# Attention pooling on eight cores: a small load issued later, one constant moved to the first load, two GpSimd steps exchanged

## The chip, the cores and the metric

The kernel runs on one Trainium2 chip, on all 8 cores, each with a share of the batch and no exchange between them. The time is the device time in microseconds (us) of the slowest core. The kernel before has a median of 52.24 us over three runs (52.06 to 52.31).

## The reference, cut to what matters

For each of 512 batch rows there are 200 tokens of width 128 (`x`), one candidate vector `c` of width 128, and a mask:

```python
att_input = concatenate([x, c, x * c], axis=-1)      # 512 x 200 x 384
h = att_input @ W1 + b1                              # hidden width 128
h = where(h >= 0, h, a * h)                          # a is one slope
scores = h @ W2 + b2
weights = softmax(where(mask, scores, -inf))         # over the 200 tokens
y = einsum('bt,btd->bd', weights, x)
```

W1 has three blocks of 128 rows: `w1a` meets x, `w1b` meets c, `w1c` meets x * c.

## The kernel before, in words

A core has 64 batch rows. `x` lies with D on the partitions, 200 tokens a row. For each row the kernel builds an own weight matrix w_eff = w1a + w1c * c (128 x 128), so that the hidden layer of a row is one product w_eff with x of the row (`hidden`, L497). VectorE builds it for some quads of 4 rows in one instruction a row (L356, w1a read from PSUM, where ScalarE has copied it, L329), GpSimd for the others in two instructions a quad (L248 multiply, L252 add). GpSimd has quads 2, 4, 6, 7, 9, 10, 11, 13, 14, 15 in this order. The part that is alike for all tokens of a row, w1b times c plus b1, is a bias: one product for all rows (`bias_of_rows`, L512), moved to SBUF by ScalarE (L332) and then used in every relu (L298).

The leaky slope is split: a*h + (1-a)*relu(h). The linear part is a product of x with columns that come from W2, the slope and W1 (`wx`, L441, then `x_weights`, L364). The relu part uses `relu_weights` (L265), which needs w2 and a*w2 (`w2_lin`, L261). Scores come from L539 and L549 in groups of 16, 16, 16, 12 and 4 rows; softmax and the weighted sums follow on ScalarE, VectorE and TensorE (L311, L372, L380 to L402, L571, L602).

Data arrives in these DMAs. ScalarE's queue issues, in this order: `first` (w1a, w1c, the candidates; L325), `w2_row` (512 bytes; L326), `second` (w1b, b1, w2, the slope a, b2 and small constants; L327). SyncE's queue issues x in twelve pieces of 1, 1, 2, 2, 2, 4, 4, 4, 4, 8, 16, 16 rows (L220), with the mask ahead of row 16 (L218), and then a second copy of the last rows by tokens (L223). Each piece has its own semaphore.

Every engine follows an order written out by hand. TensorE's begins: ten warm-up products (L610), rows 0 and 1, the product of w2's row (L508), rows 2 and 3, rows 4 and 5, the bias (L512, which waits for `second`), rows 6 and 7, half of the first group's x products (L539), rows 8 to 15, the rows' constants (L520), the rest of the first group's scores, and so on. VectorE's begins: quads 0 and 1, a wait for `second` and for the product of w2's row, the two products for `wx` (L441), the first columns (L364), quad 3, a wait for the bias, its copies (L450), quad 5.

Of the kernel before, what the change touches and what calls it, by code (L numbers as in the profile page):

```python
# [6 lines left out]
BATCH, TOKENS, D, H = 512, 200, 128, 128  # L7
ROWS = BATCH // CORES
P = 128
# [3 lines left out]
PLACES = 4  # L13
# [38 lines left out]
POOL_QUADS = [2, 4, 6, 7, 9, 10, 11, 13, 14, 15]  # L52
# [3 lines left out]
LEAST_MAX = -1e38  # L56


FIRST = {"w1a": H, "w1c": H, "cand": ROWS}
SECOND = {"w1b": H, "b1": 1, "w2": 1, "a": 1, "b2": 1, "place": PLACES, "less_high": 1,  # L60
          "less_middle": 1, "pick": BLOCK_ROWS}


# [13 lines left out]
def build(nc, x_in, x_tok_in, first_in, second_in, w2_row_in, mask_in, out, out_turned):  # L77
# [3 lines left out]
    with ExitStack() as ctx:  # L81
# [11 lines left out]
        second = sb("second", [P, SECOND_COLS])  # L93
# [40 lines left out]
        def of(name):  # L134
            for tile, at in ((first, FIRST_AT), (second, SECOND_AT)):
                if name in at:
                    return tile[:, at[name]]
# [43 lines left out]
        def summed_ps(k, r):  # L181
# [7 lines left out]
        first_loaded, second_loaded, w2_row_loaded, mask_loaded = (  # L189
            sem("first_loaded"), sem("second_loaded"), sem("w2_row_loaded"), sem("mask_loaded"))  # L190
# [44 lines left out]
        @block.gpsimd  # L235
        def _(pool):
            def mask_low_for(j):
                nc.gpsimd.tensor_scalar(mask_low[:, j, :], mask[:, j, :], -MASKED, MASKED, ALU.mult,
                                        ALU.add).then_inc(mask_scaled, 1)

            def mask_add_for(j):
                pool.wait_ge(mask_scaled, j + 1)
                nc.gpsimd.tensor_scalar(mask_add[:, j, :], mask_low[:, j, :], 1.0, row_const[:, j:j + 1], ALU.mult,  # L243
                                        ALU.add).then_inc(mask_ready, 1)

            def build_w(quad):
                rows, i = slice(quad * QUAD, (quad + 1) * QUAD), POOL_QUADS.index(quad)
                nc.gpsimd.tensor_tensor(w_eff[:, rows, :], of("w1c").unsqueeze(1).to_broadcast([P, QUAD, H]),  # L248
                                        of("cand")[:, rows].unsqueeze(2).to_broadcast([P, QUAD, H]),
                                        ALU.mult).then_inc(pool_scaled, 1)  # L250
                pool.wait_ge(pool_scaled, i + 1)
                nc.gpsimd.tensor_tensor(w_eff[:, rows, :], w_eff[:, rows, :],  # L252
                                        of("w1a").unsqueeze(1).to_broadcast([P, QUAD, H]),
                                        ALU.add).then_inc(pool_built, 1)

            nc.gpsimd.memset(x_weights[:, :], 0.0).then_inc(columns_zeroed, 1)
            nc.gpsimd.memset(relu_weights[:, :], 0.0).then_inc(columns_zeroed, 1)
            pool.wait_ge(first_loaded, 16)
            build_w(POOL_QUADS[0])
            pool.wait_ge(second_loaded, 16)  # L260
            nc.gpsimd.tensor_tensor(w2_lin[:, :], of("w2"), of("a"), ALU.mult).then_inc(w2_scaled, 1)  # L261
            pool.wait_ge(w2_scaled, 1)
            pool.wait_ge(columns_zeroed, 2)
            own = relu_weights[:, :].rearrange("p (r s) -> p r s", s=USED + 1)[:, :, 0:USED:PLACES]
            nc.gpsimd.tensor_tensor(own, of("w2").unsqueeze(2).to_broadcast([P, PLACES, PARTS]),  # L265
                                    w2_lin[:, :].unsqueeze(2).to_broadcast([P, PLACES, PARTS]), ALU.subtract
                                    ).then_inc(w2_placed, 1)
            build_w(POOL_QUADS[1])
            build_w(POOL_QUADS[2])
            pool.wait_ge(mask_loaded, 16)  # L270
            mask_low_for(0)
            pool.wait_ge(const_ready, 1)
            mask_add_for(0)
            build_w(POOL_QUADS[3])
            pool.wait_ge(parts_ready, 1)
            build_w(POOL_QUADS[4])
            mask_low_for(1)
            mask_add_for(1)
            build_w(POOL_QUADS[5])
            build_w(POOL_QUADS[6])  # L280
            pool.wait_ge(parts_ready, 2)
            mask_low_for(2)
            mask_add_for(2)
            build_w(POOL_QUADS[7])
            mask_low_for(3)
            mask_add_for(3)
            build_w(POOL_QUADS[8])
            pool.wait_ge(parts_ready, 3)
            build_w(POOL_QUADS[9])


        @block.scalar
        def _(act):
            def relus(quad):
                for pair in range(quad * QUAD_PAIRS, (quad + 1) * QUAD_PAIRS):
                    act.wait_ge(h_ready, pair + 1)
                    for row in range(pair * PAIR, (pair + 1) * PAIR):
                        done = nc.scalar.activation(relu[:, row, :],  # L298
                                                    hidden_of(row), ACT.Relu,
                                                    bias=bias[:, row:row + 1])  # L300
                    done.then_inc(relu_ready, 1)

            def exps_of(k):
                act.wait_ge(max_ready, k + 1)
                if k >= 2:
                    if k - 2 < SPREAD_GROUPS:
                        act.wait_ge(parts_ready, k - 1)
                    else:
                        act.wait_ge(turned_summed, k - 1 - SPREAD_GROUPS)
                if k < SPREAD_GROUPS:  # L310
                    nc.scalar.activation(exps[:, k % 2, 0:TOKENS], neg_score[:, k % 2, :], ACT.Exp, scale=-1.0,  # L311
                                         bias=neg_max[:, k % 2:k % 2 + 1], accum_out=exps[:, k % 2, TOKENS:W_HALF]
                                         ).then_inc(exp_ready, 1)
                else:
                    nc.scalar.activation(exps[:, k % 2, 0:TOKENS], neg_score[:, k % 2, :], ACT.Exp, scale=-1.0,  # L315
                                         bias=neg_max[:, k % 2:k % 2 + 1]).then_inc(exp_ready, 1)

            def scale_rows(k, quads):
                for r in quads:
                    slot = slots_of(k).start + r  # L320
                    act.wait_ge(inv_ready, slot + 1)
                    nc.scalar.activation(y_turned[:, slot, :], summed_ps(k, r)[:, 0:D], ACT.Copy,
                                         scale=inv_turned[:, slot:slot + 1]).then_inc(rows_scaled[k], 1)

            act.dma_start(first[:, :], first_in).then_inc(first_loaded, 16)  # L325
            act.dma_start(w2_row[:, :], w2_row_in).then_inc(w2_row_loaded, 16)  # L326
            act.dma_start(second[:, :], second_in).then_inc(second_loaded, 16)  # L327
            act.wait_ge(first_loaded, 16)
            nc.scalar.copy(w1a_ps, of("w1a")).then_inc(w1a_copied, 1)  # L329
            act.wait_ge(second_loaded, 16)  # L330
            act.wait_ge(bias_summed, 1)
            nc.scalar.activation(bias[:, 0:ROWS], bias_ps, ACT.Identity, bias=of("b1")).then_inc(bias_ready, 1)  # L332
            act.wait_ge(bias_ready, 1)
            for quad in range(0, 4):
                relus(quad)
            exps_of(0)
            for quad in range(4, 8):
                relus(quad)
            exps_of(1)
            for quad in range(8, 12):  # L340
                relus(quad)
            exps_of(2)
            relus(12)
            relus(13)
            relus(14)
            exps_of(3)
            relus(15)
            exps_of(4)
            scale_rows(3, range(GROUP_QUADS[3]))
# [3 lines left out]
        def _(dve):  # L353
            def build_w(quad):
                for row in range(quad * QUAD, (quad + 1) * QUAD):
                    nc.vector.scalar_tensor_tensor(w_eff[:, row, :], of("w1c"), of("cand")[:, row:row + 1], w1a_ps,  # L356
                                                   ALU.mult, ALU.add).then_inc(built, 1)
# [77 lines left out]
            dve.wait_ge(w1a_copied, 1)  # L435
            build_w(0)
            build_w(1)
            dve.wait_ge(second_loaded, 16)
            dve.wait_ge(w2_row_summed, 1)
            for i, part in enumerate(("w1a", "w1c")):  # L440
                nc.vector.tensor_tensor_reduce(wx_product[:, i, :], w2_row_ps, of(part), scale=of("a"), scalar=0.0,  # L441
# [13 lines left out]
                dot_weights_of(j)  # L455
            build_w(8)
            dve.wait_ge(const_summed, 1)
            nc.vector.tensor_scalar(row_const[:, :], const_ps, of("b2"), None, ALU.add).then_inc(const_ready, 1)  # L458
            build_w(12)
            for k in range(SPREAD_GROUPS):  # L460
# [242 lines left out]
```

## Time and profile before

| | |
|---|---|
| median of three runs | 52.24 us |
| profiled execution | 51.94 us |
| its longest span, core 1 | 50.2 us |
| spans of the eight cores | 49.6 to 50.2 us |
| PE, POOL, DVE, ACT busy on core 1 | 91%, 55%, 62%, 53% |
| DMA | 8.83 MB, mean 176 GB/s |

A span runs from a core's first to its last instruction; the profiled time is 1.7 us more than the longest one. PE is TensorE, DVE is VectorE, ACT is ScalarE, POOL is GpSimd, SP is SyncE; a q behind a name is the engine's own sequencer, which issues DMAs. The granted clock of TensorE is 0.985 to 1.000 of full speed on all cores.

### The profile page before, as it was taken

How to read it: one execution, taken by the hardware profiler on the slowest of the kernel's cores; microseconds unless marked ns; L12 is line 12 of the kernel's file. 1: busy time of each engine (PE TensorE's matmuls, PEld its weight loads, DVE VectorE, ACT ScalarE, POOL GpSimd, SP SyncE). 2: the span in 40 equal slices, each digit the busy share in tenths (PEclk: the TensorE clock that was granted, in tenths of full speed). 3: DMA queues.
4: the chain of work that ended last, by engine and by line, in shares of the span. 5: the costliest groups of instructions: out<-in, count | busy, mean ns of one | idle time of the engine just before them, and what ended most of it. 6: DMA issues, size and time to landing. Idle time of an engine off the chain costs nothing.

```text
span 50.2 us, 1498 instructions; the slowest of 8 cores (49.6 to 50.2 us)
## 1 busy us (share of the span) xinstructions
PE 45.6 (91%) x550; PEld 33.7 (67%) x550; DVE 31.3 (62%) x167; ACT 26.6 (53%) x78; POOL 27.5 (55%) x36
## 2 busy tenths in 40 slices
PE   2999939999999999999999999999999999999700
PEld 1334719869875996976679699565988666578400
DVE  3006907999996362967956099497435936975520
ACT  0272000499990599795019969800896913837300
POOL 5208907999609939999991899993059300000000
PEclk9999999999999999999999999999999999999999
DMA  0399699899999999999997888884000000000000
GB/s 0 67 289 64 187 293 277 278 267 320 342 362 403 322 340 347 327 343 316 320 251 156 197 205 215 180 208 100 21 0 0 0 0 0 13 0 0 19 5 2
DMA packets 2770, 8.83 MB, mean 176 GB/s; under 512 B 419, under 2 KB 1452, under 8 KB 2508
## 3 DMA queue, kind: packets, MB, share of 16 engines
q1 hardware_dynamic: 2474, 8.50, 58.2%
q10 hardware_dynamic: 290, 0.24, 2.2%
q8 instruction: 4, 0.07, 0.5%
q14 instruction: 2, 0.02, 0.1%
HBM read 8.71 MB, written 0.03 MB: 174 GB/s over the span
## 4 chain that ended last, share of the span: by engine, by line
PE 79%; DMA 12%; SPq 2%; DVE 1%; issue 1%; DVEq 0%
PE h_bank L497 42%; PE s_bank L539 12%; DMA x<-x_in 12%; PE s_bank L549 11%; PE w_banks L571 4%; PE w_banks L497 3%; PE h_bank L602 2%; PE h_bank L584 2%; SPq L220 2%; PE s_bank L602 1%; PE w_banks L602 1%; DVE y_turned L427 1%; PE w_banks L520 1%; DVE turned L410 0%; PE s_bank L512 0%
## 5 line engine op out<-in xcount | busy, mean ns | idle before, releaser
L497 PE MATMUL h_bank<-x,w_eff 128*128 128x200 f32 x120 | 23.0, 342 | 0.9 <-DMA x<-x_in 0.9
L497 PEld LDWEIGHTS h_bank<-x,w_eff 128*128 128x128 f32 x120 | 20.5, 193 | 3.1 <-issue 2.0
L298 ACT ACTIVATE relu<-h_bank,bias 128x200 f32<-128x200 f32 x60 | 20.5, 438 | 1.5 <-PE h_bank L497 1.4
L402 DVE CUSTOM_DVE_ANT_0 product<-w_banks,x 128x200 f32<-128x200 f32 x48 | 13.9, 354 | 0.0
L248 POOL TENSOR_TENSOR w_eff<-first 128x512 f32<-128x512 f32 x10 | 10.4, 1040 | 5.7 <-DVE parts L383 3.4
L252 POOL TENSOR_TENSOR w_eff<-w_eff,first 128x512 f32<-128x512 f32 x10 | 12.8, 1276 | 0.8
L356 DVE SCALAR_TENSOR_TENSOR w_eff<-first,w_banks 128x128 f32<-128x128 f32 x24 | 6.6, 336 | 2.9 <-ACT w_banks L329 2.9
L539 PE MATMUL s_bank<-x,x_weights 128*12 128x200 f32 x128 | 6.6, 334 | 0.0
L549 PE MATMUL s_bank<-relu,relu_weights 128*12 128x200 f32 x128 | 6.3, 333 | 0.0
L311 ACT ACTIVATE exps<-neg_score,neg_max 128x200 f32<-128x200 f32 x3 | 1.4, 463 | 7.7 <-DVE neg_max L372 7.7
L610 PE MATMUL h_bank<-zeros 128*128 128x512 bf16 x10 | 4.4, 631 | 0.9 <-DVE zeros L430 0.9
L549 PEld LDWEIGHTS s_bank<-relu,relu_weights 128*12 128x12 f32 x128 | 3.6, 93 | 1.7
L390 DVE RECIPROCAL inv_total<-w_banks 128x8 f32<-128x8 f32 x6 | 1.2, 207 | 5.4 <-PE w_banks L571 5.4
L539 PEld LDWEIGHTS s_bank<-x,x_weights 128*12 128x12 f32 x128 | 3.0, 92 | 2.3 <-issue 1.1
L402 DVE DVE_READ_ACCUMULATOR2_ANT weighted<- 128x1 f32 x48 | 4.0, 83 | 0.0
L372 DVE CUSTOM_DVE_ANT_0 neg_score<-s_bank,mask_add 128x200 f32<-128x200 f32 x5 | 1.8, 367 | 3.0 <-issue 2.0
L610 PEld LDWEIGHTS h_bank<-zeros 128*128 128x128 bf16 x10 | 1.3, 143 | 3.1 <-issue 2.2
L332 ACT ACTIVATE bias<-s_bank,second 128x64 f32<-128x64 f32 x1 | 0.3, 316 | 5.4 <-PE s_bank L512 5.4
L243 POOL TENSOR_SCALAR mask_add<-mask_low,row_const 128x200 f32<-128x200 f32 x4 | 1.7, 432 | 1.8 <-DVE row_const L458 1.5
L315 ACT ACTIVATE exps<-neg_score,neg_max 128x200 f32<-128x200 f32 x2 | 0.9, 464 | 3.1 <-DVE neg_max L372 3.1
L380 DVE SCALAR_TENSOR_TENSOR less<-exps,second 128x201 f32<-128x201 bf16 x3 | 1.3, 439 | 1.9 <-ACT exps L311 1.9
L329 ACT ACT_TABLE_LOAD x1 | 1.3, 1283 | 2.2 <-issue 2.2
(50 smaller groups left out, 28.9 us busy)
## 6 DMA issues: line engine op xcount, KB each, us to landing
x<-x_in SPq DMA_DIRECT2D x2, 1600.0 KB, 17.6
x_tok<-x_tok_in SPq DMA_DIRECT2D x2, 884.0 KB
x<-x_in SPq DMA_DIRECT2D x4, 400.0 KB, 8.3
x<-x_in SPq DMA_DIRECT2D x1, 800.0 KB, 10.4
x<-x_in SPq DMA_DIRECT2D x3, 200.0 KB, 5.9
x<-x_in SPq DMA_DIRECT2D x2, 100.0 KB, 2.9
first<-first_in ACTq DMA_DIRECT2D x1, 160.0 KB, 3.1
mask<-mask_in SPq DMA_DIRECT2D x1, 100.0 KB, 8.3
```

The costliest lines, as they stand in the source:

```text
L248: nc.gpsimd.tensor_tensor(w_eff[:, rows, :], of("w1c").unsqueeze(1).to_broadcast([P, QUAD, H]), of("cand")[:, rows].unsqueeze(2).to_broadc ...
L252: nc.gpsimd.tensor_tensor(w_eff[:, rows, :], w_eff[:, rows, :], of("w1a").unsqueeze(1).to_broadcast([P, QUAD, H]), ALU.add).then_inc(pool_ ...
L298: done = nc.scalar.activation(relu[:, row, :], hidden_of(row), ACT.Relu, bias=bias[:, row:row + 1])
L356: nc.vector.scalar_tensor_tensor(w_eff[:, row, :], of("w1c"), of("cand")[:, row:row + 1], w1a_ps, ALU.mult, ALU.add).then_inc(built, 1)
L372: nc.vector.tensor_tensor_reduce(neg_score[:, k % 2, :], s_bank[:, 0:TOKENS], mask_add[:, block_of(k), :], scale=-1.0, scalar=-LEAST_MAX, ...
L402: done = nc.vector.tensor_tensor_reduce(product[:, r * QUAD + g, :], places[:, r, g, 0:TOKENS], x[:, row, :], scale=1.0, scalar=0.0, op0=A ...
L497: done = nc.tensor.matmul(hidden_of(row), w_eff[:, row, :], x[:, row, :], start=True, stop=True)
L539: nc.tensor.matmul(scores(k, g), dot_weights(row), x[:, row, :], start=(r == 0), stop=False)
L549: done = nc.tensor.matmul(scores(k, g), relu_dot_weights(place_of(k, r)), relu[:, row_of(k, r, g), :], start=False, stop=(r == last))
L571: done = nc.tensor.matmul(w_banks[:, g, r * W_HALF:(r + 1) * W_HALF], upper_halves(of("place"))[at, start + r:start + r + 1].to_broadcast( ...
L602: done = nc.tensor.matmul(summed_ps(k, r)[QUADRANT * g:QUADRANT * (g + 1), :], turned[:, c, at:at + 1].to_broadcast([PART_TOKENS, QUADRANT ...
L610: nc.tensor.matmul(h_bank[0][:, :], zeros[:, 0:1].to_broadcast([P, P]), zeros[:, 0:1].to_broadcast([P, 512]), start=True, stop=True)
```

## The change

The slope `a` leaves the second load and becomes the last column of the first, which grows from 320 to 321 words a partition; the second shrinks from 154 to 153. ScalarE issues the second load behind its copy of w1a instead of ahead of it. GpSimd builds its second quad ahead of its wait for the second load. VectorE no longer waits for the second load ahead of L441; the wait stands ahead of the instruction that adds b2 (L458).

```diff
-FIRST = {"w1a": H, "w1c": H, "cand": ROWS}
-SECOND = {"w1b": H, "b1": 1, "w2": 1, "a": 1, "b2": 1, "place": PLACES, "less_high": 1,
+FIRST = {"w1a": H, "w1c": H, "cand": ROWS, "a": 1}
+SECOND = {"w1b": H, "b1": 1, "w2": 1, "b2": 1, "place": PLACES, "less_high": 1,
           "less_middle": 1, "pick": BLOCK_ROWS}
...
             build_w(POOL_QUADS[0])
+            build_w(POOL_QUADS[1])
             pool.wait_ge(second_loaded, 16)
             nc.gpsimd.tensor_tensor(w2_lin[:, :], of("w2"), of("a"), ALU.mult).then_inc(w2_scaled, 1)
...
-            build_w(POOL_QUADS[1])
             build_w(POOL_QUADS[2])
...
             act.dma_start(w2_row[:, :], w2_row_in).then_inc(w2_row_loaded, 16)
-            act.dma_start(second[:, :], second_in).then_inc(second_loaded, 16)
             act.wait_ge(first_loaded, 16)
             nc.scalar.copy(w1a_ps, of("w1a")).then_inc(w1a_copied, 1)
+            act.dma_start(second[:, :], second_in).then_inc(second_loaded, 16)
             act.wait_ge(second_loaded, 16)
...
             build_w(1)
-            dve.wait_ge(second_loaded, 16)
             dve.wait_ge(w2_row_summed, 1)
...
             dve.wait_ge(const_summed, 1)
+            dve.wait_ge(second_loaded, 16)
             nc.vector.tensor_scalar(row_const[:, :], const_ps, of("b2"), None, ALU.add).then_inc(const_ready, 1)
```

## Rows read from the trace of the kernel before

**Rows 1.** The page, parts 1 and 5: busy time; groups with mean ns of one.

```profile
PE 45.6 (91%) x550; PEld 33.7 (67%) x550; DVE 31.3 (62%) x167; ACT 26.6 (53%) x78; POOL 27.5 (55%) x36
...
L248 POOL TENSOR_TENSOR w_eff<-first 128x512 f32<-128x512 f32 x10 | 10.4, 1040 | 5.7 <-DVE parts L383 3.4
L252 POOL TENSOR_TENSOR w_eff<-w_eff,first 128x512 f32<-128x512 f32 x10 | 12.8, 1276 | 0.8
```

**Rows 2.** Spans and clocks of the cores.

```profile
core 0: 50.0 us, clock 0.993
core 1: 50.2 us, clock 0.999
...
core 4: 49.6 us, clock 1.000
```

**Rows 3.** Chain of waits, core 1, 0 to 17 us: start, length, what.

```profile
1.65 5.87 DMA x<-x_in
...
7.56 1.62 PE h_bank L497 x8
9.18 0.17 PE s_bank L512 x2
...
11.76 2.03 PE h_bank L497 x12
```

**Rows 4.** Chain of waits, core 0, 0 to 17 us.

```profile
2.13 5.84 DMA x<-x_in
...
8.02 0.94 PE h_bank L497 x4
8.96 0.17 PE s_bank L512 x2
...
11.54 2.25 PE h_bank L497 x12
```

**Rows 5.** Windows, core 1: DMA share and GB/s are the last columns.

```profile
3.50:5.50 2.00, 2.00 (x7) 1.08 (x5) 1.29 (x5) 0.27 (x1) 1.55 (x2) 1.00 0.85 92
5.50:8.00 2.50, 1.63 (x8) 1.21 (x8) 1.14 (x5) 0.00 (x0) 0.95 (x2) 1.00 0.97 273
```

**Rows 6.** The page, part 6: DMA issues, KB each, us to landing.

```profile
x<-x_in SPq DMA_DIRECT2D x3, 200.0 KB, 5.9
...
first<-first_in ACTq DMA_DIRECT2D x1, 160.0 KB, 3.1
mask<-mask_in SPq DMA_DIRECT2D x1, 100.0 KB, 8.3
second<-second_in ACTq DMA_DIRECT2D x1, 77.0 KB, 5.9
```

**Rows 7.** Timeline, core 1, 0 to 17 us: start, length, instruction, idle before.

```profile
1.82 0.35 ACTq L327 DMA_DIRECT2D second<-second_in  x1
...
3.82 0.27 ACT L329 COPY w_banks<-first 128x128 f32<-128x128 f32 x1 [0.34 <-DMA first<-first_in]
...
6.21 0.48 PE L508 MATMUL w_banks<-w_row,ones 1*128 1x128 f32 x2
...
7.73 0.35 DVE L441 CUSTOM_DVE_ANT_0 wx_product<-w_banks,first,second 128x128 f32<-128x128 f32 x1 [1.36 <-DMA second<-second_in]
7.78 0.19 POOL L261 TENSOR_TENSOR w_lin<-second 128x1 f32<-128x1 f32 x1 [1.52 <-DMA second<-second_in]
...
8.47 0.84 DVE L364 TENSOR_SCALAR x_weights<-first,wx 128x48 f32<-128x48 f32 x1
...
10.01 0.87 PE L539 MATMUL s_bank<-x,x_weights 128*12 128x200 f32 x16
...
13.71 0.37 PE L520 MATMUL w_banks<-w_lin,bias_of_place 128*12 128x1 f32 x32
```

**Rows 8.** Timeline, core 4, 0 to 10 us.

```profile
4.46 0.27 ACT L329 COPY w_banks<-first 128x128 f32<-128x128 f32 x1 [1.03 <-DMA first<-first_in]
...
8.54 0.33 PE L512 MATMUL s_bank<-first,second 128*128 128x64 f32 x2
```

More of the change, by code:

```diff
@@ L668 @@
     second = dict(w1b=w1[1], b1=np.asarray(L0_rec_b1).reshape(H, 1), w2=np.asarray(L0_rec_W2).reshape(H, 1),
-                  a=np.broadcast_to(np.asarray(L0_rec_a).reshape(1, 1), (P, 1)),
                   b2=np.broadcast_to(np.asarray(L0_rec_b2).reshape(1, 1), (P, 1)),
                   **place_constants())
+    slope = np.broadcast_to(np.asarray(L0_rec_a).reshape(1, 1), (P, 1))
     second = np.concatenate([second[name] for name in SECOND], axis=1)
@@ L687 @@
         in_maps.append({"x_in": np.ascontiguousarray(x_rows.transpose(2, 0, 1)), "x_tok_in": x_tok,
-                        "first_in": np.concatenate([w1[0], w1[2], cand_all[rows].T], axis=1),
+                        "first_in": np.concatenate([w1[0], w1[2], cand_all[rows].T, slope], axis=1),
                         "second_in": second, "w2_row_in": np.asarray(L0_rec_W2).reshape(1, H), "mask_in": mask.reshape(P, BLOCKS, TOKENS)})
```

## The prediction

> **What bounds the kernel now.** I read the page first. TensorE is busy for 45.6 of 50.2 us [rows 1]; every other engine is at or under 62%. So the end can move only through TensorE's few idle times, and those lie at the start. The cores come next: 1 is the slowest, 0 stands 0.2 us behind it and the best are at 49.6 [rows 2]. Only what moves cores 0 and 1 moves the time.
>
> The chain of waits of core 1 then says where TensorE's unbroken run begins. It waits for the third piece of x (rows 2 and 3, issued at 1.65, landed 5.87 later, 7.52), computes rows 2 to 5 in 1.62 us, and goes on with the bias at 9.18 [rows 3]; every later piece of the chain up to 17 us is TensorE's. Core 0 is one piece further on: its chain runs through the fourth piece (rows 4 and 5), issued at 2.13 and landed at 7.97, and the bias follows at 8.96 [rows 4]. In the same chains the twelve matmuls of rows 10 to 15 take 2.03 us on core 1 and 2.25 on core 0: core 0 loses another 0.22 there, which I read as rows 12 to 15 arriving just too late for it. So the first 12 us are set by the arrival of x, piece by piece.
>
> The windows show why x is late: from 3.5 to 5.5 us the DMA engines are 85% busy but move only 92 GB/s, against 273 GB/s behind it [rows 5]. The second load is issued at 1.82, in front of that stretch, and takes 5.9 us, as the 200 KB pieces of x do [rows 6, 7].
>
> **The change, part by part.** The sum is made against the profiled execution (51.94 us, span 50.2); the median of the runs stands 0.30 above it, and the difference is applied to that median.
>
> *Second load later.* It leaves the queues at 1.82 and comes back behind the copy of w1a. I take the issue as beginning when the copy does, 3.82 on core 1 (at its latest, behind the copy's end, 4.09) [rows 7]; core 4 is the latest, 4.5 to 4.7 [rows 8]. Nothing else waits on ScalarE's queue: its next step needs the bias. How long will it take to land? The trace has no such issue. From below: the first load, with nothing ahead of it, took 3.1 us for twice the bytes [rows 6], so 6.9 on core 1. From above: the mask, issued at about the same time on SyncE's queue with seven pieces of x ahead, took 8.3 [rows 6], so 12.1. I take about 4 us, the lower end being nearer, because the load has its own queue and its own earlier 5.9 us had the whole slow stretch inside. That is 7.8 on core 1 and 8.5 on core 4. Needed it is behind rows 4 and 5, at about 9.0 on core 1 (within the 1.62 us that begin at 7.56, whose modelled end is 9.18) and at 8.54 on core 4 [rows 3, 8]. On core 1 that is a margin of 1.2 us. On core 4 there is none, but that core is 0.6 us shorter than the slowest [rows 2] and may lose that much. Cost: nothing.
>
> The Trainium skill, "DMA: Bandwidth & Descriptors", section "Queues, rings and completion order", says that a DMA engine takes turns between the queues that have work for it, a packet from each. By that the load needs no longer than the pieces of x beside it, and my 4 us hold; no row here has a small load issued into a long queue of x, so it isn't shown.
>
> *What x gains.* The load's 77 KB are 0.28 us at 273 GB/s [rows 5, 6]. They go out of the way of the third piece, which on core 1 can then land up to 0.3 us earlier. But they come back at about 5 to 5.5 us, while the fourth piece (rows 4 and 5) is on its way, and must be through before it by the 4 us above. For the fourth piece the same bytes lie ahead as before, so it lands when it did: 7.97 on core 0, and on core 1, by the 5.9 us of the 200 KB pieces from its issue at 2.12, at 8.05 [rows 4, 6] (the issue as on core 0). On core 1 rows 4 and 5 now start at 7.56 + 0.81 = 8.37 and could start at 8.1: a gain of up to 0.25, of which I take half, 0.12, since the third piece need not come early enough. Core 0 starts rows 4 and 5 on the landing already and gains nothing; its loss at row 12 stays too, for rows 0 to 15, the first and the second load are the same bytes in any order. Core 0 is then the slowest at 50.0. Sum: 50.16 becomes 50.04, a gain of 0.1 us. Its ends: 0 (the third piece doesn't come earlier) and 0.25.
>
> *Slope in the first load.* One word of 321 more in a transfer of 3.1 us [rows 6], 0.01 us in proportion, and w1a and w_eff wait for it. Its cover: rows 0 and 1 are done and TensorE stands idle until 7.5 for x, so even 0.5 us later would cost nothing. The Trainium skill has a rule against this edit, in the same page's "How a descriptor splits into AXI transactions": a descriptor that doesn't start on a 256-byte boundary costs extra beats, and lines of 321 words no longer start on one where those of 320 did. By its count the first load might take a fifth longer, some 0.2 us of transfer as my estimate, still inside the cover; no run here shows it yet.
>
> *VectorE.* It loses the wait of 1.36 us ahead of L441 and keeps the one for the product of w2's row, which ends at 6.69: L441 starts near 6.75 instead of 7.73 [rows 7]. The columns (L364), ready at 9.31 now, come up to 1 us earlier. TensorE wants them at 10.01 [rows 7]: worth nothing either way. The wait set ahead of b2 (L458, after 14 us) is for something landed by 8.5: nothing. Were the load as late as 12.1, it would still be nothing there.
>
> *GpSimd.* Quad 4 moves ahead of the wait for the load. It can begin where that wait of 1.52 us began, at 6.26 [rows 7], and with its 1.04 for the multiply and 1.28 for the add [rows 1] ends near 8.6. The two small instructions, the first of 0.19 us, follow then instead of at 7.78. The first of their results is wanted by L520 at 13.71 [rows 7], the second by L549 behind it: margins of over 4 us. The quads behind come up to 1.5 us earlier; TensorE doesn't wait for GpSimd in the chain now [rows 3]. Nothing.
>
> So the forecast is 52.24 - 0.12 = 52.1 us, no change that a measurement of this kernel can tell (that takes about 0.5%, 0.26 us).
>
> **The rivals.** *Faster: the slow stretch gets shorter.* If the 92 GB/s of 3.5 to 5.5 us come from having the two kinds of packets in flight together, or if engines held up there serve a fixed number of packets, then x gets the places that the second load had, and all pieces up to row 15 land 0.3 to 0.8 us earlier, core 0's row 12 included. The bias then wants the second load at 8.2 to 8.5, which caps the gain. Price: -0.3 to -0.7, about 51.75. For it: the stretch begins where the second load's packets could first be under way. Against it: x's own third piece is as slow in it, and the DMA engines are 85% busy in it, so they are held up and not short of turns [rows 5].
>
> *Slower, mechanism one: TensorE waits for the second load.* The place is L512, in the middle of TensorE's order, with rows 6 and 7 and everything else queued behind it, and relu on ScalarE behind it too. It decides from a landing of about 9.0 on core 1 (8.9 on core 0) [rows 4]; each microsecond beyond is one on the end. By the load's own 5.9 us [rows 6] it lands at 9.7 on core 1 and costs 0.7: 52.9. On core 4 it would land at 10.4 and cost 1.8, less its 0.6 of room: 1.2, so 53.4. Against it: much of those 5.9 us was the slow stretch.
>
> *Slower, the extreme: it queues behind x.* If the load is served in order of issue with SyncE's pieces, it lands as the mask does, at 12.1, and costs 12.1 - 9.0 = 3.1: 55.3. For it: it did land right behind the piece issued before it (7.7 against 7.52) [rows 3, 6, 7]. Against it: two transfers issued 0.2 us apart, each served in turn, would land so too.
>
> *Slower, a third: the bytes leave idle room.* If the slow stretch is independent of what is in the queues, the second load crossed it for nothing; afterwards its 0.28 us are taken from x at full rate, and rows 4 and 5 and row 12 come up to 0.28 later on all cores. Price: up to +0.28, about 52.4.
>
> **How the numbers follow.** Forecast (nothing that counts moves, 51.95 to 52.3): 0.42. Shorter slow stretch: 0.28. Second load late at L512: 0.14. Room lost: 0.08. Queued behind x: 0.08. Faster by over 0.5% holds the 0.28 and 0.10 of the forecast's near end: 0.38. Slower holds the 0.08 of queueing, 0.12 of the late landing and 0.06 of the lost room, 0.26. Within 0.5% stays 0.36. The range goes from 51.65, most of the faster case, to 52.9, the late landing as core 1 would pay it; it leaves out the queueing case and the far ends. The likeliest case's own range is 51.95 to 52.3.
>
> **What would show it.** In the trace after: the issue of the second load at 3.9 to 4.8 and a landing under 8.5; L512 right behind rows 4 and 5 with no idle time put down to the second load (else mechanism one, its length being the price); the chain through the fourth piece on all cores, landing within 0.1 of the 8.0 of core 0 (earlier: the faster rival; later by 0.2 or more: room lost); 3.5 to 5.5 us still near 100 GB/s; L441 right behind the product of w2's row. The prediction is wrong if x's fourth piece moves by more than 0.25 us either way, or if L512 waits by more than that on core 0 or 1.

## The result: 58.2 us, 11% slower

The changed kernel takes 58.2 us (median of six runs, 57.77 to 58.82), the kernel before 52.28 beside it. The ratio is 1.109, 95% interval 1.104 to 1.115. The profiled execution took 57.77 us; all eight cores are longer, 54.7 to 56.0 us against 49.6 to 50.2. On three of the four chips used below the kernel before itself takes 53.7 to 54.4 us, with a mean granted clock near 0.95 on the cores of one die or of both, so where no interval is given there, medians stand side by side or single cores whose clock was whole.

The page of the changed kernel, parts 1, 2, 5 and 6 (in part 2 a digit is a tenth, for 1.4 us each):

```profile
span 56.0 us, 1498 instructions; the slowest of 8 cores (54.7 to 56.0 us)
...
PE 48.1 (86%) x550; PEld 35.7 (64%) x550; DVE 31.0 (55%) x167; ACT 27.0 (48%) x78; POOL 27.5 (49%) x36
...
PE   3999690049999999999999999999999999999810
...
PEclk9999999955555999999999999999999999999999
...
L512 PE MATMUL s_bank<-first,second 128*128 128x64 f32 x2 | 0.7, 447 | 3.7 <-DMA second<-second_in 3.7
...
x<-x_in SPq DMA_DIRECT2D x3, 200.0 KB, 5.1
...
first<-first_in ACTq DMA_DIRECT2D x1, 160.5 KB, 2.9
mask<-mask_in SPq DMA_DIRECT2D x1, 100.0 KB, 8.1
```

Part 2 of the kernel before, for TensorE (1.25 us a slice; its PEclk line is 9 throughout):

```profile
PE   2999939999999999999999999999999999999700
```

Two things show before any detail. TensorE has a hole of two slices where it had none, put down to the second load, and behind it five slices at half of its clock. In rows 1 it was busy 45.6 us; the same instructions now take 48.1.

The chain of waits of core 1, which answers to [rows 3], from 0 to 25 us:

```profile
0.74 2.86 DMA first<-first_in
...
3.63 8.27 DMA second<-second_in
11.90 0.04 issue
11.94 0.69 PE s_bank L512 x2
12.63 1.44 PE w_banks L497 x4
14.07 1.46 PE s_bank L539 x16
15.53 1.63 PE w_banks L497 x4
...
22.16 2.90 PE h_bank L497 x16
```

and the same place in the chain of the kernel before:

```profile
9.35 0.73 PE w_banks L497 x4
10.08 0.80 PE s_bank L539 x16
10.88 0.88 PE w_banks L497 x4
```

The chain of the changed kernel no longer runs through x at all. It is the first load, the issue of the second, 8.27 us until that lands at 11.90, and TensorE behind it. Then the same matmuls take about twice as long: the two fours of L497 take 1.44 and 1.63 us against 0.73 and 0.88.

The same stretch of work, from L512 to row 16, in windows of the kernel before (columns as in [rows 5], the clock third from the end):

```profile
9.02:16.32 7.30, 7.29 (x120) 5.47 (x119) 6.83 (x24) 5.52 (x17) 5.55 (x7) 1.00 1.01 333
```

and of the changed kernel:

```profile
9.00:11.94 2.94, 0.00 (x0) 0.00 (x0) 0.00 (x0) 0.00 (x0) 0.00 (x0) 0.90 0.91 270
11.94:22.16 10.22, 10.22 (x119) 8.06 (x119) 5.74 (x19) 5.82 (x17) 4.59 (x8) 0.69 1.01 331
```

On core 1 these two windows are the whole account. L512 starts 2.92 us later (11.94 against 9.02), and the work from it to row 16 takes 2.92 more (10.22 against 7.30) at a mean granted clock of 0.69. Together 5.84; the spans differ by 56.0 - 50.2 = 5.8, and behind row 16 both kernels need the same 33.8 us. The mask, issued at 4.02 us, lands 8.1 later, at 12.1: the second load has taken a place just ahead of it.

### The profile page after: what moved, and what is told of

Same layout as the page of the kernel before. It is cut to its first block, busy times and chain, and to the rows that moved or that the text cites. A ratio compares the mean times of both kernels' runs of the same rounds, so it can differ in the third digit from the quotient of the medians.

```text
span 56.0 us, 1498 instructions; the slowest of 8 cores (54.7 to 56.0 us)
## 1 busy us (share of the span) xinstructions
PE 48.1 (86%) x550; PEld 35.7 (64%) x550; DVE 31.0 (55%) x167; ACT 27.0 (48%) x78; POOL 27.5 (49%) x36
## 4 chain that ended last, share of the span: by engine, by line
PE 74%; DMA 20%; DVE 1%; issue 0%; DVEq 0%; ACT 0%
PE h_bank L497 36%; DMA second<-second_in 15%; PE s_bank L539 12%; PE s_bank L549 10%; PE w_banks L497 5%; DMA first<-first_in 5%; PE w_banks L571 3%; PE h_bank L602 2%; PE h_bank L584 2%; PE s_bank L602 1%; PE s_bank L512 1%; PE w_banks L602 1%; DVE y_turned L427 1%; PE w_banks L520 1%; DVE turned L410 0%
## 5 line engine op out<-in xcount | busy, mean ns | idle before, releaser
L497 PE MATMUL h_bank<-x,w_eff 128*128 128x200 f32 x120 | 23.4, 346 | 0.5 <-DMA x<-x_in 0.5
L497 PEld LDWEIGHTS h_bank<-x,w_eff 128*128 128x128 f32 x120 | 20.8, 196 | 2.6 <-issue 1.9
L539 PE MATMUL s_bank<-x,x_weights 128*12 128x200 f32 x128 | 7.3, 359 | 0.0
L311 ACT ACTIVATE exps<-neg_score,neg_max 128x200 f32<-128x200 f32 x3 | 1.4, 463 | 8.0 <-DVE neg_max L372 8.0
L449 DVE COPY bias_of_place<-bias 128x64 f32<-128x64 f32 x3 | 1.8, 647 | 4.8 <-ACT bias L332 4.8
L512 PE MATMUL s_bank<-first,second 128*128 128x64 f32 x2 | 0.7, 447 | 3.7 <-DMA second<-second_in 3.7
L497 PE MATMUL w_banks<-x,w_eff 128*128 128x200 f32 x8 | 3.4, 574 | 0.0
## 6 DMA issues: line engine op xcount, KB each, us to landing
x<-x_in SPq DMA_DIRECT2D x1, 800.0 KB, 11.2
```

The source lines that it names most:

```text
L449: nc.vector.tensor_copy(bias_of_place[:, :, :, part * PLACES:(part + 1) * PLACES], bias[:, :].rearrange("p (j r g) -> p j g r", r=PLACES, ...
L497: done = nc.tensor.matmul(hidden_of(row), w_eff[:, row, :], x[:, row, :], start=True, stop=True)
L539: nc.tensor.matmul(scores(k, g), dot_weights(row), x[:, row, :], start=(r == 0), stop=False)
```

## The experiments

Each run is compared with the kernel before on its own chip. Landings are those of the profiled execution of each run, one execution on eight cores.

**The load alone, and everything but the load.** From the changed kernel, in `e1_load_back`:

```diff
             act.dma_start(w2_row[:, :], w2_row_in).then_inc(w2_row_loaded, 16)
+            act.dma_start(second[:, :], second_in).then_inc(second_loaded, 16)
             act.wait_ge(first_loaded, 16)
             nc.scalar.copy(w1a_ps, of("w1a")).then_inc(w1a_copied, 1)
-            act.dma_start(second[:, :], second_in).then_inc(second_loaded, 16)
```

> The changed kernel with the second load alone put back ahead of ScalarE's copy; the slope in the first load, VectorE without its early wait and GpSimd's second quad ahead of the w2 products stay. Theory A (the whole loss is the place of that load in the order of issue): 52.1 to 52.4 us, ratio to the kernel before 0.995 to 1.005, second load landing near 7 us and L512 waiting for nothing. Rival (one of the other three parts costs too, for instance lines of 321 words off a 256-byte boundary): 52.8 or more.

Measured: 52.17 us against 51.98, ratio 1.0002 (0.9965 to 1.0039). With the load in front, the other three parts cost nothing and bring nothing that can be measured. That includes the 321-word lines: averaged over the eight cores, the first load lands after 3.2 to 3.4 us in the runs with 321 words (3.4 in the changed kernel) and after 3.1 to 3.2 in the three with 320. By the Trainium skill, "DMA: Bandwidth & Descriptors", section "How a descriptor splits into AXI transactions", a descriptor off a 256-byte boundary costs extra beats. If these are the 0.1 to 0.2 us, they hide in the wait for x; the time doesn't show them.

`e2_load_only` is the mirror image, the kernel before with the one line moved:

> The kernel before with nothing but the second load moved behind the copy of w1a; VectorE and GpSimd keep their early waits for it. Theory A: the second load lands at 11.9 to 12.5 us as in the changed kernel, L512 waits 3.1 to 3.7 us for it. VectorE's quad 3 and the columns and GpSimd's quad 4 now begin at 12 instead of 7 to 8, so 58 us or up to 1 us more than the changed kernel (58 to 59.5). Rival (the parts made to go with the move hide nothing): the same 58.2 within 0.5.

Measured: 57.94 us, ratio 1.115 (1.108 to 1.122), which overlaps the changed kernel's interval. On core 1, the slowest, L512 waits 3.4 us for the load. The rival of this run holds: with TensorE this late, VectorE's 5.9 us of waiting ahead of L441 hides too. So the whole loss is the place of one 77 KB load.

The expected landing was a miss, though: it was 11.9 to 12.5 us on one core only, and on the eight it ran from 10.3 to 12.6. The early ones are cores 0, 2 and 6, here core 0:

```profile
3.59 6.74 DMA second<-second_in
```

On these three ScalarE began the issue only 0.03 to 0.06 us behind SyncE's issue of rows 12 to 15, and the load landed 0.4 to 1.1 us ahead of that piece, behind rows 8 to 11. Where two issues on two queues overlap like this, the load can take the place one further ahead; L512 then waited 1.9 to 2.2 us.

**Why does it take 8 us? The order of issue.** `e4_hold_x` leaves the load where the changed kernel has it and lets SyncE issue fewer pieces ahead of it:

```diff
+                if i == HOLD_AT:                    # HOLD_AT = 4, the piece of rows 6 and 7
+                    sp.wait_ge(w1a_copied, 1)
                 rows = slice(X_STARTS[i], X_STARTS[i] + n)
                 sp.dma_start(x[:, rows, :], x_in[:, rows, :]).then_inc(x_loaded[i], 16)
```

> The changed kernel, second load still behind the copy, but SyncE holds the pieces of x from row 6 on until the copy is done (about 3.9 us), so that they are issued behind the second load. Theory A (served in order of issue over both queues): the second load, issued at 3.6 to 4.8, lands right behind rows 4 and 5 and ahead of rows 6 and 7, at 8 to 8.4 us instead of 12; L512 waits under 0.4; clock 1.00; time 52.2 to 52.9. Rival B (a load from ScalarE's queue takes about 8 us beside a busy queue of x, because it gets few turns): it still lands at 10.5 or later and the time is 55 or more.

Measured: 52.62 us, ratio 1.010 (1.004 to 1.016). The same load, from the same queue, at the same time, against the same total of x, now lands after 3.0 to 4.6 us; on the eight cores that is at 7.1 to 8.3, 7.7 on average. From the page of that kernel:

```profile
x<-x_in SPq DMA_DIRECT2D x3, 200.0 KB, 4.5
...
second<-second_in ACTq DMA_DIRECT2D x1, 76.5 KB, 3.7
```

TensorE stands idle for the load on one core only, core 5, and 0.1 us there. The 1% left looks like the price of holding x back: on core 3, the slowest, row 6 waits 0.7 us for its piece and row 8 another 1.1, its piece landing at 11.8. (The profile puts the second wait down to a GpSimd instruction that ended at the same moment; the weights of rows 8 to 11 were done at 6.7.)

`e13_hold_last_piece` is the point between, with `HOLD_AT = 6`, so that only rows 12 to 15 and what follows are held:

> The changed kernel, second load still issued by ScalarE behind its copy, with SyncE holding only rows 12 to 15 and what follows until the copy is done. Two pieces more are ahead of the load than in the run that held from row 6 on (rows 6 and 7, rows 8 to 11), one fewer than in the changed kernel. If it is served in its place in the order of issue: it lands with or just behind rows 8 to 11, at 9.9 to 10.6 us, between the 7.7 of that run and the 12.1 of the changed kernel; L512 waits 1 to 2 us; the time is 1 to 2 us over the kernel before if TensorE keeps its clock, 3 to 4 if it loses it. Rival (it needs only a little of ScalarE's queue to itself): 8 to 9 us.

Measured: the load lands at 9.6 to 10.6 us, 10.1 on average; the time is 55.05 us beside 53.72. Three points in one row, with the last piece of x issued ahead of the load: rows 4 and 5, 7.7 us; rows 8 to 11, 10.1; rows 12 to 15, 12.1 (the changed kernel). Each is 0.5 to 0.6 us behind the average landing of that piece (7.1, 9.7 and 11.6). A time that the load needs by itself, or a share of turns that it gets, would not move so. The packets in the trace say the same. On core 1 of the changed kernel the load's 128 packets of 612 bytes begin between 8.3 and 11.4 us, none in the first 4.6 us behind the issue at 3.63; in the kernel before, issued at 1.82, they begin between 3.5 and 7.1. The load isn't slow, it starts late.

**Whose queue?** `e7_sync_behind_6` has SyncE issue the load between rows 12 to 15 and the mask:

> The changed kernel with the second load issued by SyncE between rows 12 to 15 and the mask, at about 4.0 us: the same place in time as in the changed kernel, but in SyncE's queue, where order is certain. Theory A: it makes no difference whose queue it is, landing 11.7 to 12.5 us, time 57.5 to 58.7, as the changed kernel. Rival B (own queue gets turns, only few): in SyncE's queue it lands later than in the changed kernel by 0.5 or more, or the changed kernel's landing was no place in an order at all.

Its chain of waits, core 2, 0 to 16 us:

```profile
4.03 7.77 DMA second<-second_in
11.80 0.04 issue
11.84 0.43 PE s_bank L514 x2
```

It lands at 10.9 to 11.8 us, 11.5 on average, 0.4 behind rows 12 to 15 as in the changed kernel (0.5); 58.51 us. Being in ScalarE's queue gave the load no advantage that shows over standing in SyncE's.

`e5_gpsimd_issue` gives it to GpSimd, whose loads appear in the trace under another queue and kind (q0, software):

```diff
             pool.wait_ge(first_loaded, 16)
+            nc.gpsimd.dma_start(second[:, :], second_in).then_inc(second_loaded, 16)
...
-            act.dma_start(second[:, :], second_in).then_inc(second_loaded, 16)
```

> The changed kernel with the second load issued by GpSimd, right behind its wait for the first load, at the same time (3.6 to 4.8 us) as ScalarE issues it in the changed kernel. Theory A1 (ScalarE's and SyncE's loads pass one stage in order of issue, which GpSimd's don't): it lands at 6 to 8.5 us, L512 waits under 0.5, time 52 to 53.5. Rival A2 (the order is kept in the DMA engines themselves, whoever issues): it lands at 11.5 to 12.5 and the time is 57.5 or more. A GpSimd issue may take longer than the others, and delays GpSimd's first quad, wanted by TensorE at 10.4.

Its chain of waits, core 4:

```profile
4.07 7.49 DMA second<-second_in
11.56 0.04 issue
11.60 0.62 PE s_bank L512 x2
```

My first theory fell here: it lands at 11.2 to 12.4 us, and the median is 59.44 (three executions of 58.8 to 59.5, and one of 112.64 that nothing here explains). The stage that keeps the order isn't one that only ScalarE and SyncE share. To see that GpSimd's loads aren't slow by themselves, `e12_gpsimd_early` puts the same line ahead of the wait:

> The changed kernel with the second load issued by GpSimd ahead of its wait for the first load, at about 1.6 us, the time at which ScalarE issues it in the kernel before. If what counts is when a load is issued among the others, on whichever queue: it lands at 6.0 to 7.7 us, with rows 2 to 5, 5 to 6 us from its issue. If a load from GpSimd's queue is slow by itself: 9 us or later.

GpSimd's timeline on core 2, and what its landing row says:

```profile
1.50 0.72 POOL L258 DMA_DIRECT2D second<-second_in  x1
...
DMA to landing us min/median/max: 5.6/5.6/5.6
```

Its time is 54.61 us beside 54.41. Issued at 1.5, it lands at 6.4 to 7.1 us on the eight cores, with rows 2 to 5, as the load of the kernel before does. So on three queues the same holds: a load lands with the pieces of x that were issued around it.

**The second half of the loss.** `e3_busy_wait` gives TensorE something to do ahead of L512:

```diff
             def bias_of_rows():
+                for _ in range(BUSY):                                   # 7
+                    nc.tensor.matmul(w_banks[:, 0, :], zeros[:, 0:1].to_broadcast([P, P]),
+                                     zeros[:, 0:1].to_broadcast([P, 512]), start=True, stop=True)
                 pe.wait_ge(second_loaded, 16)
```

> The changed kernel with seven more products of zeros (128 x 512, bf16) on TensorE ahead of its wait for the second load, in a bank that is free there: about 3 us of work in place of 3.3 to 3.7 us of waiting. Theory A2 (of the 5.9 us lost, 3.3 to 3.7 are the wait and the rest is TensorE at its lower clock of 1.2 GHz behind it): granted clock 1.00 throughout, wait unchanged in its end (11.9 to 12.5 us), time 55.3 to 55.8. Rival (the rest is due to VectorE, GpSimd and ScalarE being late behind the bias): time stays at 57.5 or more with the clock at 1.00.

A miss in its number: 57.07 us, ratio 1.100. The seven products took 1.69 us together, 0.24 each, not the 0.43 of the warm-ups, so 0.9 to 2.2 us of waiting stayed. But the cores split: 0 to 5 had a clock of 0.987 to 1.000 and spans of 52.2 to 53.6, cores 6 and 7 clocks of 0.955 and 0.958 and spans of 54.6 and 54.4. The slowest core sets the time. `e9_busy_14` has fourteen:

> As the run with seven products of zeros ahead of L512, but fourteen, since there each took 0.24 us and TensorE still waited 1.2 to 1.8 us. Fourteen are 3.4 us, the whole wait. Theory A2 (the second half of the loss is TensorE's lower clock): granted clock 1.00 on all cores, L512 at 12 to 12.6, spans 53.0 to 54.0, time 55.0 to 55.8, so 3 to 3.6 over the kernel before. Rival (late work of the other engines is the second half): 57 or more with the clock at 1.00.

Measured: 56.92 us, above the 55.0 to 55.8 expected, beside 54.17 for the kernel before: 2.75 more, where on the same chip the two runs that sit the wait out idle, `e7_sync_behind_6` and `e5_gpsimd_issue` (2.4 to 3.8 us), have 4.3 and 5.3 more. From 12 to 20 us the granted clock is 1.00 on all eight cores; over the whole span it is 0.992 to 1.000 on cores 4 to 7. Core 5's window from L512 to row 16:

```profile
12.25:19.52 7.27, 7.27 (x119) 5.83 (x119) 5.91 (x19) 5.51 (x17) 4.43 (x7) 1.00 1.03 339
```

7.27 us, as the 7.30 of the kernel before, though L512 starts at 12.25 and VectorE, GpSimd and ScalarE are as late as in the changed kernel. The span of that core is 53.4 where the kernel before had 49.7 on its core 5, and L512 starts 3.5 us later than there: the late start, and little else. With the clock kept, the second half of the loss is gone; it isn't the other engines' lateness.

**Is there a place that gains?** If order of issue is all, the load belongs right behind rows 4 and 5. `e6_sync_behind_3` and, on another chip, `e10_sync_behind_3_again`:

```diff
                 sp.dma_start(x[:, rows, :], x_in[:, rows, :]).then_inc(x_loaded[i], 16)
+                if i == SECOND_BEHIND:                                  # 3
+                    sp.dma_start(second[:, :], second_in).then_inc(second_loaded, 16)
...
-            act.dma_start(second[:, :], second_in).then_inc(second_loaded, 16)
```

> The changed kernel with the second load issued by SyncE right behind the piece of rows 4 and 5 (about 2.6 us), ahead of rows 6 and 7. Theory A: it lands 0.1 to 0.3 behind rows 4 and 5, at 7.7 to 8.2 us, before TensorE wants it (8.4 to 8.8); the pieces up to row 5 come 0.1 to 0.3 earlier than in the kernel before; clock 1.00; 51.8 to 52.1 us, ratio 0.993 to 1.000. Rival (order of issue isn't what counts, only ScalarE's queue against SyncE's): no fixed place behind rows 4 and 5.

> The changed kernel with the second load issued by SyncE right behind the piece of rows 4 and 5, once more, since its first timing shared a chip whose one die ran slower throughout. There the load landed at 7.7 us on average and rows 4 and 5 at 7.4, 0.46 earlier than in the kernel before. If the arrival of rows 4 and 5 sets the end: 0.2 to 0.45 us less than the kernel before, ratio 0.991 to 0.997. Rival (rows 6 to 15, whose bytes ahead are the same, take the gain back): 0.997 to 1.002.

The load lands at 7.3 to 8.1 and 7.5 to 8.3 us, 0.2 to 1.3 behind rows 4 and 5 of its core, which come at 7.4 and 7.3 on average, half a microsecond before the 7.8 of the kernel before. The first timing gives 53.72 beside 54.17 us without an interval; the second 0.9983 (0.9943 to 1.0022). No gain is shown. `e11_place_only` is the same place in the kernel before, without the other three parts:

> The kernel before, with nothing changed but the second load's place: issued by SyncE behind rows 4 and 5. VectorE still waits for it ahead of L441 and GpSimd ahead of its second quad, now until about 7.7 us instead of 7.1. If the other three parts of the change only give slack: the same ratio as the run with them, within 0.004. Rival (they are what makes the later place possible): slower than that run by 0.5% or more.

0.9993 (0.995 to 1.0035), the same. Its chain of waits on the slowest core, 5, points to what takes the gain:

```profile
3.59 7.19 DMA x<-x_in
10.78 0.14 issue
10.91 0.91 PE w_banks L499 x4
```

TensorE, earlier by then, waits for the piece of rows 8 to 11, issued at 3.59 and landed at 10.78. The bytes ahead of that piece are the same here as in the kernel before. This is read from one core of one execution, and no run tested it.

## Why the prediction was wrong

The step that failed is the landing of the second load: "I take about 4 us, the lower end being nearer, because the load has its own queue and its own earlier 5.9 us had the whole slow stretch inside." It took 7.4 to 8.5 us, the upper end from the mask's row, not the lower one from the first load's [rows 6]. Both reasons given for the choice were wrong. Its own queue is worth nothing, as the same load in SyncE's and GpSimd's queues shows. And the 5.9 us were not a time of its own to be shortened by leaving out the slow stretch: they were the 5.87 us of the piece issued just before it [rows 3].

The right case was on the list, "it queues behind x", with landing (12.1, measured 11.90 on core 1) and delay of L512 (3.1, measured 2.92) sized well, at a chance of 0.08. Its argument against was weak: that two transfers issued 0.2 us apart would land together by turns too. That row couldn't tell the two cases apart, so it should have left both near even; with one rival at 3 us and more, that would have moved the range.

The price of that rival was also too low by its second half: 55.3 forecast, 58.2 measured. The prediction counted a stalled TensorE at its waiting time alone. The 2.92 us lost to the half clock behind it had no term.

Turns between queues: the Trainium skill, "DMA: Bandwidth & Descriptors", section "Queues, rings and completion order", has each DMA engine go round its queues packet by packet. As the prediction read it, the load would have landed near rows 4 and 5, at 7.8 us. The runs differ: a load on another queue, issued behind seven pieces of x, was not served ahead of the pieces issued before it. The measurement decides; where in the chip the order is kept stays open, since a load from GpSimd's queue kept its place as well.

The other steps, one by one:

- The issue of the load: forecast at the copy, 3.82 to 4.7 us; measured 3.6 to 4.8. Right.
- Rows 2 and 3 up to 0.3 us earlier: they land at 6.4 us on average over the cores, against 6.8. Right in kind, a little more than forecast.
- Rows 4 and 5 unmoved: 7.9 against 7.8 on average, but that agreement is luck. Core by core the piece moved by more than the 0.25 us that the prediction allowed (7.22 against 8.07 on core 1, 8.37 against 7.97 on core 0). In the six other runs in which the load lands behind rows 8 to 11 or later, it averages 7.5 to 7.7; in the three kernels with the load in front, 7.8 to 7.9. So this step fell with the first: the load's bytes are no longer ahead of the piece, and it comes 0.2 to 0.3 us earlier, of no use to a TensorE that waits for the load.
- The other two rivals, the shorter slow stretch and the lost room, have no support. From 3.5 to 5.5 us core 1 moves 79 GB/s, 92 before [rows 5], and the cores 133 on average, 137 before; rows 12 to 15 land at 11.6 against 11.5.
- VectorE's products of w2: forecast 6.75, measured 6.16. GpSimd's second quad: forecast 6.26 to 8.6, measured 6.01 to 8.40. Right in kind, hidden in any case.
- The w2 products of GpSimd: forecast at 8.6, measured 11.97, behind the load. Their cover held, since TensorE's L520 had moved to 19.7 by then.
- The slope in the first load: nothing in the time, right.
- The forecast of 52.1 us is what the kernel does with the load in front: 52.17 in `e1_load_back`, but without the 0.1 us that moving it was to bring.

## What to carry to other kernels

A small load that something on the critical path needs has to be issued in its turn. While the queues are as full of x as here, look for the last piece issued ahead of it on any queue: on average the load landed 0.2 to 0.6 us behind that piece, whichever engine issued it. Where two issues overlapped, the order between the two could turn. Moving it behind a wait on one engine moves it behind everything that another engine issues meanwhile, here four more pieces of x, 1.2 MB, and 5 us of landing (7.1 to 12.1). And a stall of TensorE of 3 us or so cost about twice its length in this kernel, except where something kept the engine at work.

## What the runs showed of the hardware

**The clock behind a wait.** In the changed kernel TensorE waited 2.7 to 3.7 us for the load, and on every core its granted clock fell to 0.50, its 1.2 GHz level: for 3 to 7 us, and longest on cores 1 and 6, whose spans are the longest too. Shorter waits split. The 1.9 to 2.2 us of three cores of `e2_load_only` lowered the clock on all three; 0.9 to 2.2 us in `e3_busy_wait` left it whole on six cores and lowered it on two, whose waits were 2.0 us; 0.9 to 1.8 us in `e13_hold_last_piece` left it whole behind the wait on all but core 1, with a wait of 1.7. Two cores of `e13_hold_last_piece`, windows with TensorE's wait and with the work behind it, first core 1 and then core 2 (the clock is third from the end):

```profile
8.50:10.20 1.70, 0.00 (x0) 0.00 (x0) 0.00 (x0) 0.00 (x0) 0.00 (x0) 1.00 0.86 279
10.20:18.00 7.80, 7.78 (x98) 6.24 (x102) 5.61 (x18) 5.82 (x17) 3.57 (x7) 0.78 1.04 339
...
8.50:10.60 2.10, 0.30 (x2) 0.00 (x0) 1.47 (x5) 0.00 (x0) 0.40 (x1) 1.00 0.95 282
10.60:18.00 7.40, 7.38 (x119) 5.60 (x119) 5.91 (x19) 5.52 (x17) 4.48 (x7) 1.00 1.03 338
```

Core 1 gets through 98 matmuls in 7.8 us at a mean clock of 0.78, core 2 through 119 in 7.4 at 1.00, after waits of 1.7 and 1.8 us. The length of the wait alone doesn't decide it; what else does, these runs don't show.

**Fall and return.** The fall can come late in the wait or behind it. On cores 1 and 6 of the changed kernel the clock was at 0.50 for the last 0.6 and 1.0 us of the wait; on the other six it fell 0 to 1.4 us after TensorE had begun again. It came back while TensorE worked: on core 1 it was 0.50 from 12 to 18 us and 1.00 from 19 on. The same 512-column product took 0.43 us among the warm-ups at the start and 0.24 in mid-kernel, while the granted clock is shown as 1.00 for both.
